# Second attention of a four-stage network: the residual row enters the output projection through TensorE, and ScalarE writes the sum back

**Trace summary.** One profiled execution on the slowest core, in us unless ns is written; L12 is line 12 of the kernel. 1 busy time (PEld: TensorE's weight loads), 2 busy tenths in 40 slices (PEclk: granted clock), 3 DMA queues, 4 the chain that ended last, 5 costly groups with the idle time before them and its releaser, 6 DMA issues. The chain is left out here.

```text
span 1607.1 us, 38278 instructions
## 1 busy us (share of the span) xinstructions
PE 1381.1 (86%) x12965; PEld 1155.6 (72%) x12994; DVE 1166.4 (73%) x2820; ACT 941.7 (59%) x2055; POOL 1084.7 (67%) x826
## 2 busy tenths in 40 slices
PE   2799999999858866989889898735999999999996
PEld 2577777777646644666666665435999999999996
DVE  4488888888948854999999999673555556655563
ACT  0588887887823335666666665372555555555553
POOL 3888888988225523767677777524777777777774
PEclk7799999999989987999999999767999999999998
DMA  5777777788210016545355464097777777778774
GB/s 198 161 190 213 187 189 209 174 204 222 87 33 0 0 46 131 126 107 124 102 113 118 98 135 84 15 384 263 210 216 212 206 214 217 212 207 229 211 203 113
DMA packets 115620, 255.71 MB, mean 159 GB/s; under 512 B 14880, under 2 KB 74528, under 8 KB 109280
## 3 DMA queue, kind: packets, MB, share of 16 engines
q1 hardware_dynamic: 74832, 151.32, 36.4%
q0 software_dynamic: 37440, 102.26, 23.1%
q10 hardware_dynamic: 3280, 1.25, 0.3%
HBM read 193.70 MB, written 61.08 MB: 159 GB/s over the span
## 5 line engine op out<-in xcount | busy, mean ns | idle before, releaser
L1199 POOL TENSOR_TENSOR c_pr<-c_ex,c_rden 128x1024 f32<-128x1024 f32 x128 | 253.2, 1982 | 130.4 <-DVE c_rden L1256 129.7
L2014 PE MATMUL e_ps_y<-e_w_high,e_hT 128*128 128x256 f32 x1248 | 231.5, 285 | 10.4 <-DMA e_w_low<-weights_low,low_at 10.0
L1998 PE MATMUL e_ps_h<-e_rowsT,e_w_high 128*128 128x256 f32 x1248 | 238.5, 284 | 1.7 <-DMA e_w_low<-weights_low,low_at 1.7
L1831 ACT ACTIVATE e_h<-e_ps_h,e_b_now 128x256 f32<-128x256 f32 x312 | 129.6, 466 | 168.6 <-PE e_ps_h L1998 153.8
L333 ACT ACTIVATE a_pr<-a_masked,a_nmx 128x256 f32<-128x256 f32 x512 | 216.9, 499 | 2.7 <-DVE a_nmx L484 2.7
L1889 POOL DMA_INDIRECT e_w_low<-weights_low,low_at x156 | 162.2, 1040 | 61.3 <-issue 36.0
L1998 PEld LDWEIGHTS e_ps_h<-e_rowsT,e_w_high 128*128 128x128 f32 x1248 | 200.9, 192 | 2.1 <-issue 2.1
L2014 PEld LDWEIGHTS e_ps_y<-e_w_high,e_hT 128*128 128x128 f32 x1248 | 191.0, 189 | 14.3 <-issue 13.9
L484 DVE CUSTOM_DVE_ANT_0 a_masked<-a_ps_s,a_mask_f 128x256 f32<-128x256 f32 x512 | 186.3, 420 | 6.8 <-PE a_ps_s L648 3.8
L1935 DVE TENSOR_TENSOR e_hT<-e_h,e_hT 128x512 fp32r<-128x512 f32 x156 | 108.1, 693 | 109.1 <-ACT e_hT L1839 108.1
L1237 DVE TENSOR_REDUCE c_mxb<-c_ps_s 128x64 bf16<-128x1024 f32 x128 | 153.0, 1195 | 46.6 <-PE c_ps_s L1361 43.8
(11 more groups left out here) (229 smaller groups left out, 3083.8 us busy)
## 6 DMA issues: line engine op xcount, KB each, us to landing
a_w_whole<-in_w SPq DMA_DIRECT2D x16, 1024.0 KB, 8.4
weights_low<-a_w_low SPq DMA_DIRECT2D x16, 1024.0 KB, 5.5
w<-in_w SPq DMA_DIRECT2D x8, 2048.0 KB, 22.5
a_k_stacked<-k_parts SPq DMA_DIRECT2D x96, 128.0 KB, 7.0
c_k_stacked<-k_parts SPq DMA_DIRECT2D x96, 128.0 KB, 4.4
k_parts<-a_k_parts SPq DMA_DIRECT2D x16, 384.0 KB, 8.3
q_parts<-a_q_parts SPq DMA_DIRECT2D x16, 384.0 KB, 8.9
a_q_stacked<-q_parts SPq DMA_DIRECT2D x16, 384.0 KB, 4.7
```

Source lines behind the costliest of these rows:

```text
L1199: pool.tensor_tensor(pr[:, i, :, qs].rearrange("p h q -> p q h"), ex[:, i % 2, qs, :], rden[:, (2 * i + u) % DENS, :].unsqueeze(2).to_broa ...
L1831: last = act.activation(h[:, p % 2, i, :], ps_h[:, f, :], ACT.Relu, bias=b1[:, f:f + 1])
L1998: last = pe.matmul(ps_h[:, f, :], w1_pair((w_high, w_low)[a], p)[:, c, P * (f % 2):P * (f % 2 + 1)], rowsT[b][:, c, :], start=c == 0 and ( ...
L2014: last = pe.matmul(ps_y[:, t, :], hT[a][:, p % 2, i, P * t:P * (t + 1)], w2_pair((w_high, w_low)[b], p)[:, i, :], start=p == 0 and t == 0 ...
```

**Old kernel.**

| what | before |
|---|---|
| median of three runs | 1606.78 us (1605.56 to 1607.78) |
| the profiled execution's own time | 1608.93 us |
| its span in the trace | 1607.1 us |
| PE / DVE / ACT / POOL busy, share of the span | 86% / 73% / 59% / 67% |
| mean granted TensorE clock | 0.951 |

**Task.**

```python
def _L1_xattn_ref(query, key, value, Wq, bq, Wk, bk, Wv, bv, Wo, bo):
    q = _split_heads(query @ Wq.T + bq)          # 16 heads of 16
    k = _split_heads(key @ Wk.T + bk)
    v = _split_heads(value @ Wv.T + bv)
    scores = jnp.einsum('bhqd,bhkd->bhqk', q, k) / jnp.sqrt(jnp.float32(D_K))
    probs = jax.nn.softmax(scores, axis=1)       # over the heads
    attn = jnp.einsum('bhqk,bhkd->bhqd', probs, v)
    return combined @ Wo.T + bo                  # combined: the heads side by side

x = x + _L1_xattn_ref(_layernorm(x, axis=-1), ctx_1024, ctx_1024, ...)
x = x + _L1_ffn_ref(_layernorm(x, axis=-1), ...)   # needs mean and variance of the new x
```

**Modification.** For each tile TensorE first multiplies the identity by the tile of `kit.x` into `ps_a`, and the output projection accumulates on top. ScalarE copies the sum to `kit.x` and then again to `row`. `add_rows` goes; VectorE, and the store of `x`, wait for ScalarE's copy (`x_kept`) where they waited for the addition. The place of each call in the engines' lists stays, so that `copy_row` is where it was on ScalarE and `wait_added` is where it was on VectorE, ahead of the maximum of units (1, 1) and (3, 1).

```diff
             def copy_row(j):
 
-                act.wait_ge(x_ready, 3 * j + 4)
+                act.wait_ge(y_ps, j + 1)
                 if not isinstance(j, int) or j > 0:
                     act.wait_ge(t_ps, j)
-                act.activation(row[:, :], kit.x[:, bass.ds(j, 1), :].rearrange("p t c -> p (t c)"), ACT.Copy).then_inc(row_ready, 1)
+                act.activation(kit.x[:, bass.ds(j, 1), :], ps_a[:, 0:1, :], ACT.Copy).then_inc(x_kept, 1)
+                act.activation(row[:, :], ps_a[:, 0, :], ACT.Copy).then_inc(row_ready, 1)
...
-            def add_rows(b, par, t):
-
-                j = QT * b + t
-                dve.wait_ge(x_biased, b + 1)
-                dve.wait_ge(y_ps, j + 1)
-                dve.tensor_tensor(kit.x[:, bass.ds(j, 1), :], kit.x[:, bass.ds(j, 1), :], ps_a[:, 0:1, :], ALU.add)\
-                    .then_inc(x_ready, 1)
-
             def wait_added(b, par, t):
-                dve.wait_ge(x_ready, 3 * (QT * b + t) + 4)
+                dve.wait_ge(x_kept, QT * b + t + 1)
...
                         elif not first:
                             denominators(b - 1, U - 1, u, False)
-                        if not first and (i, u) in ((1, 0), (3, 0)):
-                            add_rows(b - 1, 1 - par, i // 3)
...
-            def step_y(j):
-                pe.wait_ge(oT_ready, j + 1)
+            def step_y(b, t):
+
+                j = QT * b + t
                 if not isinstance(j, int) or j > 0:
                     pe.wait_ge(lg_ready, j)
                 else:
                     pe.wait_ge(wr_ready, 2)
+                pe.wait_ge(x_biased, b + 1)
+                pe.matmul(ps_a[:, 0:1, :], kit.ident[:, :], kit.x[:, bass.ds(j, 1), :], start=True, stop=False)
+                pe.wait_ge(oT_ready, j + 1)
                 for g in range(KC):
-                    last = pe.matmul(ps_a[:, 0, :], oT[:, g, :], wo[:, g, :], start=g == 0, stop=g == KC - 1)
+                    last = pe.matmul(ps_a[:, 0, :], oT[:, g, :], wo[:, g, :], start=False, stop=g == KC - 1)
                 last.then_inc(y_ps, 1)
```

More of the change, by code:

```diff
@@ L989, in attend_heads @@
         row_ready, t_ps, xT_ready, l_ps, lg_ready = sem("row_ready"), sem("t_ps"), sem("xT_ready"), sem("l_ps"), sem("lg_ready")
-        v_biased, x_biased = sem("v_biased"), sem("x_biased")
+        v_biased, x_biased, x_kept = sem("v_biased"), sem("x_biased"), sem("x_kept")
         block = ctx.enter_context(nc.Block())
@@ L1013, in save_x @@
             def save_x(b):
-                sp.wait_ge(x_ready, 3 * QT * (b + 1) + 3)
+                sp.wait_ge(x_kept, QT * (b + 1))
                 sp.dma_start(kit.out[bass.ds(b * S, S), :].rearrange("(t p) c -> p t c", p=P),
@@ L1188, in keep_mean_var @@
             def keep_mean_var(b, par):
-                pool.wait_ge(x_ready, 6 * b + 9)
+                pool.wait_ge(x_ready, 4 * b + 7)
                 pool.tensor_copy(kit.mv[:, bass.ds(QT * b, QT), :], aggr[:, par, :, :]).then_inc(mv_kept, 1)
@@ L1275, in wait_stats @@
                 dve.wait_ge(mv_kept, b + 1)
-                dve.wait_ge(x_ready, 3 * (QT * b + t) + 5)
+                dve.wait_ge(x_ready, 2 * (QT * b + t) + 4)
             def aggregate(b, par, t):
@@ L1296, in _ @@
             for t in range(QT):
-                add_rows(B - 1, 1, t)
                 wait_added(B - 1, 1, t)
@@ L1441, in body @@
                     values(b - 1, 2, 1 - par)
-                    pe.wait_ge(x_ready, 6 * b - 5)
-                    step_y(2 * b - 2)
+                    pe.wait_ge(x_ready, 4 * b - 2)
+                    step_y(b - 1, 0)
                 shift(b, 1, 0)
@@ L1465, in body @@
                 if not first:
-                    pe.wait_ge(x_ready, 6 * b - 2)
-                    step_y(2 * b - 1)
+                    pe.wait_ge(x_ready, 4 * b)
+                    step_y(b - 1, 1)
                 shift(b, 3, 0)
@@ L1487, in _ @@
             values(B - 1, 2, 1)
-            pe.wait_ge(x_ready, 6 * B - 5)
-            step_y(2 * B - 2)
+            pe.wait_ge(x_ready, 4 * B - 2)
+            step_y(B - 1, 0)
             turn_row(2 * B - 2)
@@ L1492, in _ @@
             values(B - 1, 3, 1)
-            pe.wait_ge(x_ready, 6 * B - 2)
-            step_y(2 * B - 1)
+            pe.wait_ge(x_ready, 4 * B)
+            step_y(B - 1, 1)
             turn_row(2 * B - 1)
```

**Effect.** New time over old: 1.0614, so slower.

| what | before | changed |
|---|---|---|
| median | 1606.17 us (4 runs) | 1705.82 us (4 runs, 1704.26 to 1707.48) |
| ratio to before, 95% interval | | 1.0614 (1.0600 to 1.0627) |
| span of the profiled execution | 1607.1 us | 1702.5 us |
| PE / DVE / ACT / POOL busy, share of the span | 86% / 73% / 59% / 67% | 83% / 68% / 56% / 64% |
| mean granted TensorE clock, whole span | 0.951 | 0.937 |

The kernel became 99.65 us slower. The loss lies in the third stage: from its first maximum to its last went 405.2 us before (618.9 to 1024.1) and 503.9 us after (616.9 to 1120.8), 98.7 us more. `L1237` of before is `L1238` of after; `L1339` is the identity product, `L1342` the projection, `L1090` ScalarE's copy to `kit.x`, and `L1091` its copy to `row`.

A forecast was written before the change was run, and what follows sets the result against it. VectorE was taken to bound the changed stage. A loss of 5.1 us in each of 13 batches, 66 us with saved additions counted, plus at most some 0.5 us in each of the last two, gave 1671 us, range 1648 to 1686.

The forecast's parts named there:

- VectorE bounds the stage: Changed stage: ahead of its 100 maxima VectorE idled only 14.3 us in 320.
- the saved additions: VectorE loses an addition of 0.36 us per tile, 32 in all, so 11.5 us, if nothing new holds it up.
- the new wait: Maxima of (1, 1) and (3, 1) start 2.7 and 2.4 us later, saved addition counted; 5.1 us a batch.
- The way out that was weighed against it: Waits on `copy_row` fall into existing waits, or ScalarE gets there earlier: 1595 us; over 0.2% faster has chance 0.05.
- The last two batches: End of the stage, no splits in the way: a loss of some 0.5 us each at most.
- The identity product: On TensorE, ahead of the maximum's subtraction: pushes it all back by about 0.28 us.
- a little may come back: Where VectorE waits for TensorE now, a little time may be regained; no size given.
- the forecast's sum: 5.1 us a batch over 13 batches, 66 us, and some 0.5 us at most for each of the last two: 1671 us.

**Why the prediction was wrong.**

The main cause of the 99.65 us: VectorE, which bounds this stage, was made to wait for a copy that stands late in ScalarE's list, and TensorE, idle in the same gaps, came out of them at a lower clock. VectorE waited 81.5 us in 30 waits for the copy, the waits for TensorE's scores grew from 43.8 to 71.4 us, and the additions that went gave 11.5 us back.

(i, u) names one of the eight units of scores in a batch; VectorE waits for the new row ahead of the maximum of units (1, 1) and (3, 1).

1. The forecast was that VectorE bounds the stage and that the saved additions are real. It held. With ScalarE's two copies moved up in its list, ahead of the splits of q and k, the changed kernel took 1593.2 us, 14.1 us less than the 1607.3 us of the kernel before, measured beside it.

2. The forecast was that the new wait costs 2.7 us at unit (1, 1) and 2.4 us at unit (3, 1), net of the addition, because the copy stands behind the splits of q and k. It held. Between the starts of the maximum of (1, 0) and that of (1, 1) went 3.26 us before (778.38 to 781.64) and 6.08 us after (780.57 to 786.65), 2.8 us more. Between (3, 0) and (3, 1) went 3.27 us (791.19 to 794.46) and 5.67 us (797.57 to 803.24), 2.4 us more. That is 5.2 us a batch against a forecast of 5.1. The way out that was weighed against it, that these waits fall into waits that VectorE has anyway or that ScalarE gets to the copy earlier, did not come about: VectorE idled 3.21 and 2.79 us for the copy at these two places. The last two batches, which have no splits, were forecast to lose 0.5 us each at most; their four waits took 3.8 us, 2.4 us net of their additions, so this small term was too low. Adding nothing but a wait for this copy to the kernel before gave 1699.08 us in a single run, 91.8 us more, so the place of the copy, and no new work, makes the loss.

3. The identity product was priced at 0.28 us, which is the time of one record. One product of 256 columns in float32 leaves two records: 104 such products that a later run added show as 208. The identity product and projection together, from start to end, took 1.56 us (813.09 to 814.65) where the projection took 1.13 us (778.86 to 779.99): 0.43 us more. This moved the wait at (1, 1) by some 0.15 us a batch and is not what missed.

4. The step that failed was the sum, which took the durations of the kernel before for all that is not the new wait, and so TensorE's at its full clock. The one term for VectorE's waits on TensorE, "a little may come back", had the wrong sign: they grew by 27.6 us. The gaps of the new wait are gaps on TensorE too: it stood idle 2.6 us ahead of the subtraction of unit (1, 1) and 3.07 us ahead of that of (3, 1). The granted clock of the stage fell from 1.00 to between 0.90 and 0.93. Behind a gap the product with the values took 1.95 us instead of 1.12 and the key projection 2.71 us instead of 1.99, and the maximum of unit (2, 1) then waited 1.73 us instead of 0.36. When these gaps were partly filled with products that nobody reads, the clock was back at 1.00, the waits for TensorE's scores fell to 37.0 us, and the time was 1671.18 us, 34.6 us less. So at the full clock a little did come back, 6.8 us (43.8 to 37.0), and the 1671 us of the forecast is near the time of this change without the loss of clock. That the two agree within 1 us is in part luck: the net wait for the copy was 3 us more than forecast, and 6.8 us came back where the forecast's sum leaves room for some 3. The range ended at 1686 us and had no term for the clock.

Steps 2 and 4 together: 81.5 us of waits for the copy less 11.5 us of additions is 70 us, where 67 were forecast; the 27.6 us by which the waits for TensorE grew were not forecast.

What is left open: why the clock falls behind some gaps and not behind others of the same length. Behind the gap of 3.07 us at (3, 1) of one batch it stayed at 1.00 (804 to 812 us), and behind the gap of 3.07 us at (3, 1) of the next it fell to 0.62 (836 to 840 us).

**What to carry to other kernels.**

When work moves from the engine that bounds a stage to another engine, look at where the call stands in that engine's list, and at what the list waits for ahead of it: here the same work took 1705.82 us behind two splits and 1593.2 us ahead of them. When the bounding engine gets a new wait, find the engines that idle with it, and if TensorE is one that so far had a granted clock of 1.00 with small gaps, give the forecast a term for the clock, here 34.6 us on top of about 65. Filling such gaps shows whether the clock is the cause; taking the wait away is the cure.

**What the runs showed of the hardware.**

TensorE's granted clock fell behind gaps of only 2.6 to 3.1 us. From 650 to 950 us of the kernel before, TensorE's longest single wait was 0.8 us, and with the gaps partly filled it was 1.3 us; in both the clock stayed at 1.00. In the batch shown the fall does not come in the gap but when TensorE is at work again. Three stretches of the changed kernel, one in a gap and two behind it; columns are the length, busy time of PE, PEld, DVE, ACT and POOL with counts, the granted clock, the DMA share and GB/s:

```profile
786.00:787.00 1.00, 0.00 (x0) 0.00 (x0) 0.35 (x1) 0.80 (x3) 1.00 (x1) 1.00 0.84 164
...
788.00:789.00 1.00, 1.00 (x20) 0.76 (x20) 0.81 (x2) 0.43 (x1) 0.00 (x0) 1.00 0.49 158
...
790.00:791.00 1.00, 1.00 (x24) 0.64 (x16) 1.00 (x2) 0.00 (x0) 0.72 (x1) 0.50 0.00 0
```

A clock of 0.50 is the lower of the two levels, 1.2 GHz. It fell again in batch after batch, here with 0.59 behind the gap at (1, 1) and 0.62 behind that at (3, 1):

```profile
820.00:824.00 4.00, 4.00 (x53) 2.89 (x54) 3.69 (x6) 1.41 (x2) 1.55 (x1) 0.59 0.55 121
...
836.00:840.00 4.00, 3.51 (x52) 2.79 (x52) 3.97 (x7) 1.41 (x2) 1.32 (x1) 0.62 0.33 114
```

The Trainium skill, page "TensorE: Matmul & The Clock Gate", section "HAM oscillation — how this bites in real kernels", tells of a kernel whose products wait for transfers at every step, and whose clock falls again each time. This trace agrees that it recurs, though not behind every gap: from 804 to 812 us it was 1.00.

Adding 104 products, which show as 208 records of 379 ns, made the kernel 34.6 us faster: more work on an engine can shorten the time.
